# Two attention blocks on one core: three score banks, two maxima banks, and reciprocals by way of DRAM

## What was changed

There are three banks for the scores, taken in turn, and two for the maxima. For 26 of the 32 heads (`far`: all but the last head of every iteration, and not the last three of the last iteration) the reciprocal takes another way: ScalarE copies the denominators to SBUF, a transfer spreads four rows of them over 128 partitions of 8 columns, VectorE inverts those, a second transfer writes the result to DRAM, and a third brings it back to `rden`, repeated over the rows. Product and split of these heads move to the head after the next one. The other heads keep the two halves of the reciprocal.

```diff
-MAXBANKS = 3
+MAXBANKS = 2
+SCOREBANKS = 3
...
+DEN_COPY_AT, INVERT_COLUMNS_AT = (4, 0), (5, 1)
+FAR_NORMALIZE_AT, FAR_HIGH_OUT_AT, FAR_LOW_OUT_AT = (1, 1), (2, 0), (2, 1)
+DEN_COLS = 1024 // 128
...
+LAST_SCORES = UNITS * (HEADS * ITERS - 2)
...
+def far(i, h):
+    return h != HEADS - 1 and not (i == ITERS - 1 and h >= HEADS - 3)
+
+def head_back(i, h, back):
+    n = HEADS * i + h - back
+    return (n // HEADS, n % HEADS) if n >= 0 else None
...
+        den_rows = sb("den_rows", [P, TQ])
+        den_cols = sb("den_cols", [P, DEN_COLS])
+        inverse_cols = sb("inverse_cols", [P, DEN_COLS])
+        inverse = nc.dram_tensor("inverse_denominators", (T,), F32, kind="Internal").ap()
...
-        score_t = [bank(f"score_t{u}") for u in range(HALVES)]
+        score_t = [bank(f"score_t{r}") for r in range(SCOREBANKS)]
...
         def score_bank(i, h, c, u):
-            return score_q[u] if no_maxima(i, h) and c % 2 else score_t[u]
+            s = UNITS * (HEADS * i + h) + HALVES * c + u
+            if s < LAST_SCORES:
+                return score_t[s % SCOREBANKS]
+            return [*(score_t[(LAST_SCORES + r) % SCOREBANKS] for r in range(SCOREBANKS)), score_q[0]][(s - LAST_SCORES) % 4]
...
+            def denominators_to_columns(i, h):
+                n = fars_before(i, h)
+                sp.wait_ge(den_copied, n + 1)
+                wait(sp, cols_done, n)
+                sp.dma_start(den_cols[:, :], den_rows[0:P:D, :].rearrange("j (p e) -> j p e", e=DEN_COLS)).then_inc(den_in, 16)
+
+            def inverse_to_rows(i, h):
+                n = fars_before(i, h)
+                sp.wait_ge(cols_done, n + 1)
+                wait(sp, rden_in, 16 * n)
+                sp.dma_start(inverse.rearrange("(p e) -> p e", e=DEN_COLS), inverse_cols[:, :]).then_inc(inverse_out, 16)
+
+            def inverse_back(i, h):
+                n = fars_before(i, h)
+                sp.wait_ge(inverse_out, 16 * (n + 1))
+                wait(sp, product_done, HEADS * i + h)
+                sp.dma_start(rden[:, :], inverse.rearrange("(j o t) -> j o t", j=QUARTERS, o=1).broadcast_to((QUARTERS, D, TQ))
+                             ).then_inc(rden_in, 16)
...
+            def copy_denominators(i, h):
+                n = fars_before(i, h)
+                act.wait_ge(den_mm, HEADS * i + h + 1)
+                wait(act, den_in, 16 * n)
+                nc.scalar.copy(den_rows[:, :], acc[h % 2][:, TQ:2 * TQ]).then_inc(den_copied, 1)
...
+            def invert_columns(i, h):
+                n = fars_before(i, h)
+                dve.wait_ge(den_in, 16 * (n + 1))
+                wait(dve, inverse_out, 16 * n)
+                nc.vector.reciprocal(inverse_cols[:, :], den_cols[:, :]).then_inc(cols_done, 1)
...
             def product(i, h):
-                dve.wait_ge(rden_done, 2 * (n + 1))
+                if far(i, h):
+                    dve.wait_ge(rden_in, 16 * (fars_before(i, h) + 1))
+                else:
+                    dve.wait_ge(rden_done, 2 * (nears_before(i, h) + 1))
...
-            if h > 0 or not first:
-                done = (i, h - 1) if h > 0 else (i - 1, HEADS - 1)
+            done = head_back(i, h, 2)
+            if done and far(*done):
+                if (c, u) == FAR_NORMALIZE_AT:
+                    product(*done)
+                if (c, u) == FAR_LOW_OUT_AT:
+                    head_out_low(*done)
+            done = head_back(i, h, 1)
+            if done and far(*done):
+                if (c, u) == INVERT_COLUMNS_AT:
+                    invert_columns(*done)
+            elif done:
...
             def score(i, h, c, u):
-                    back = 2 if no_maxima(i, h) and UNITS * n + HALVES * c > start else 1
-                    wait(pe, exp_done, UNITS * n + HALVES * (c - back) + u + 1)
+                    wait(pe, exp_done, s - (4 if s > LAST_SCORES + 3 else SCOREBANKS) + 1)
```

More of the change, by code:

```diff
@@ L260, in attention_blocks @@
         rden_done = sem("rden_done")
+        den_copied = sem("den_copied")
+        den_in = sem("den_in")
+        cols_done = sem("cols_done")
+        inverse_out = sem("inverse_out")
+        rden_in = sem("rden_in")
         head_done = sem("head_done")
@@ L272, in wait, with fars_before, nears_before @@
                 eng.wait_ge(s, value)
+        def fars_before(i, h):
+            return sum(far(a, b) for a in range(ITERS) for b in range(HEADS) if HEADS * a + b < HEADS * i + h)
+        def nears_before(i, h):
+            return HEADS * i + h - fars_before(i, h)
         def head_rows(h):
@@ L298, in last_bank @@
         def last_bank(k):
-            return [score_q[2], score_t[1], score_q[0], score_q[1]][k]
+            return [score_q[1], *score_t][k]
         def score_bank(i, h, c, u):
-            return score_q[u] if no_maxima(i, h) and c % 2 else score_t[u]
+            s = UNITS * (HEADS * i + h) + HALVES * c + u
+            if s < LAST_SCORES:
+                return score_t[s % SCOREBANKS]
+            return [*(score_t[(LAST_SCORES + r) % SCOREBANKS] for r in range(SCOREBANKS)), score_q[0]][(s - LAST_SCORES) % 4]
         def no_maxima(i, h):
@@ L347, in proj_bank @@
         def proj_bank(k, prologue):
-            return [*score_t, *acc, *score_t, *acc, *acc][k] if prologue else misc
+            return [*score_t[:2], *acc, *score_t[:2], *acc, *acc][k] if prologue else misc
         def bank_before(k):
@@ L450, in body @@
                         shift(i + 1, 0)
+                    done = head_back(i, h, 2)
+                    if done and far(*done):
+                        regroup(*done)
+                    done = head_back(i, h, 1)
+                    if done and far(*done):
+                        denominators_to_columns(*done)
+                        inverse_to_rows(*done)
+                    elif done:
+                        regroup(*done)
                     if h == HEADS - 1 and not last:
                         take_values(i, 0)
[L453 to L461, removed]
+                    if done and far(*done):
+                        inverse_back(*done)
                     if last and h == 3:
@@ L665, in body @@
                                             normalize(i + 1, half, (i + 1) % IMAGES, a)
-                            if (c, u) == HIGH_OUT_AT and (h > 0 or not first):
-                                head_out_high(*((i, h - 1) if h > 0 else (i - 1, HEADS - 1)))
+                            done = head_back(i, h, 2)
+                            if (c, u) == FAR_HIGH_OUT_AT and done and far(*done):
+                                head_out_high(*done)
+                            done = head_back(i, h, 1)
+                            if (c, u) == DEN_COPY_AT and done and far(*done):
+                                copy_denominators(*done)
+                            if (c, u) == HIGH_OUT_AT and done and not far(*done):
+                                head_out_high(*done)
                             if (c, u) == ((FIRST_TRANSPOSE_AT, 1) if first and h == 0 else EVAC_MAX_AT):
@@ L962, in score @@
                     pe.wait_ge(shift_in[h % 2], 16 * (4 * i + h // 2 + 1))
-                start = UNITS * (HEADS * ITERS - 2)
-                if no_maxima(i, h) and UNITS * n + HALVES * c == start + HALVES:
+                s = UNITS * n + HALVES * c + u
+                if s == LAST_SCORES + 3:
                     pe.wait_ge(max_red, UNITS * HEADS * ITERS)
                 else:
-                    back = 2 if no_maxima(i, h) and UNITS * n + HALVES * c > start else 1
-                    wait(pe, exp_done, UNITS * n + HALVES * (c - back) + u + 1)
+                    wait(pe, exp_done, s - (4 if s > LAST_SCORES + 3 else SCOREBANKS) + 1)
                 nc.tensor.matmul(score_bank(i, h, c, u)[:, :], k_stack[0:SHIFT + 1, slot, P * c:P * c + P],
```

## What the kernel has to compute

```python
# x: (2, 256, 32, 32); two blocks in a row, 8 heads of 32 channels, 1024 tokens
def _L1_conv_ref(x, qkv_w, qkv_b, proj_w, proj_b):
    qkv = jnp.einsum('oc,bct->bot', qkv_w, xf) + qkv_b[None, :, None]
    ...
    scores = jnp.einsum('bthe,bThe->bhtT', q, k) / jnp.sqrt(jnp.float32(EMB))
    attn = jax.nn.softmax(scores, axis=-1)
    out = jnp.einsum('bhtT,bThe->bthe', attn, v)
    ...
    out = jnp.einsum('oc,bct->bot', proj_w, out) + proj_b[None, :, None]
x = x + _L0_conv_ref(_gn(x), ...)      # _gn: group normalization, 32 groups
x = x + _L1_conv_ref(_gn(x), ...)      # _L0_conv_ref is the same with separate Wq, Wkv, Wp
```

## Where the time went without the edit

| what | value |
|---|---|
| median of 3 runs | 578.52 us (577.58 to 580.22) |
| the profiled execution's own time | 577.68 us |
| its span in the profile | 575.9 us |
| TensorE busy | 551.5 us (96%) |
| VectorE busy | 461.3 us (80%) |
| ScalarE busy | 345.6 us (60%) |
| GpSimd busy | 473.0 us (82%) |
| starts of two neighbouring score matmuls, nothing waiting (230.17 and 230.41 us) | 0.24 us apart |
| ScalarE's copy of 128x256 out of PSUM (at 206.12 us) | 0.37 us |
| a transfer `attn<-head_out` of 64 KB, issue to landing, median | 2.0 us |

### One profiled run, no edit

One profiled execution on the slowest core, in us unless ns is written; L12 is line 12 of the kernel. 1 busy time (PEld: TensorE's weight loads), 2 busy tenths in 40 slices (PEclk: granted clock), 3 DMA queues, 4 the chain that ended last, 5 costly groups with the idle time before them and its releaser, 6 DMA issues.

```text
span 575.9 us, 11307 instructions
## 1 busy us (share of the span) xinstructions
PE 551.5 (96%) x4182; PEld 341.4 (59%) x4182; DVE 461.3 (80%) x797; ACT 345.6 (60%) x668; POOL 473.0 (82%) x231
## 2 busy tenths in 40 slices
PE   8999898999999999999999999999999999999996
PEld 7865454667656564566766565466665666555454
DVE  5789987887787897778778898778778778887786
ACT  4526557756665556756666555866666555665772
POOL 3608888899999998989999998988999999989600
PEclk9999999999999999999999999999999999999999
DMA  8450133322244322223332422332223432432002
GB/s 301 98 124 18 38 74 75 75 46 55 53 106 111 75 55 64 46 59 75 75 74 82 98 54 64 74 74 63 58 43 96 111 74 57 91 107 61 20 20 92
DMA packets 23878, 43.74 MB, mean 76 GB/s; under 512 B 5968, under 2 KB 14416, under 8 KB 23824
## 3 DMA queue, kind: packets, MB, share of 16 engines
q1 hardware_dynamic: 23728, 42.89, 31.4%
q10 hardware_dynamic: 96, 0.13, 0.1%
HBM read 4.33 MB, written 2.10 MB: 11 GB/s over the span
## 4 chain that ended last, share of the span: by engine, by line
PE 72%; DVE 14%; POOL 6%; ACT 3%; issue 2%; DMA 1%; DVEq 0%; ACTq 0%; POOLq 0%
PE score_q L991 19%; PE acc L1017 18%; PE score_t L971 15%; PE misc L1045 10%; DVE max_part L716 7%; POOL psums L549 6%; PE acc L1034 4%; DVE rden L736 4%; ACT probs L655 2%; PE acc L1045 1%; ACT xn_hi L607 1%; DVE qk L835 1%; PE score_q L971 1%; DVE acc L744 1%; DMA xs<-in_x 1%
## 5 line engine op out<-in xcount | busy, mean ns | idle before, releaser
L716 DVE TENSOR_REDUCE max_part<-score_q 128x1 f32<-128x512 f32 x512 | 329.5, 677 | 93.2 <-PE score_q L991 92.6
L655 ACT ACTIVATE probs<-score_t 128x512 f32<-128x512 f32 x496 | 280.0, 598 | 191.2 <-PE score_t L971 188.2
L549 POOL TENSOR_TENSOR psums<-psums,probs 128x1024 f32<-128x1024 f32 x154 | 367.2, 2385 | 20.8 <-ACT probs L655 0.7
L991 PE MATMUL score_q<-k_stack,q_stack 96*128 96x512 f32 x512 | 218.9, 432 | 10.2 <-DVE max_part L716 9.3
L971 PE MATMUL score_t<-q_stack,k_stack 97*128 97x512 f32 x496 | 201.6, 408 | 5.3 <-ACT probs L655 5.2
L991 PEld LDWEIGHTS score_q<-k_stack,q_stack 96*128 96x128 f32 x512 | 96.1, 189 | 86.0 <-DVE max_part L716 35.5
L1017 PE MATMUL acc<-probs,v_now 128*32 128x256 f32 x2048 | 137.2, 385 | 0.0
L971 PEld LDWEIGHTS score_t<-q_stack,k_stack 97*128 97x128 f32 x496 | 93.9, 189 | 38.8 <-ACT probs L655 25.8
L549 POOL TENSOR_TENSOR psums<-probs 128x1024 f32<-128x1024 f32 x30 | 71.6, 2385 | 31.5 <-ACT probs L655 29.1
L1017 PEld LDWEIGHTS acc<-probs,v_now 128*32 128x32 f32 x2048 | 53.5, 109 | 63.9 <-issue 38.3
L736 DVE RECIPROCAL rden<-acc 128x128 f32<-128x128 f32 x62 | 58.5, 946 | 1.8 <-PE acc L1034 1.8
(11 more groups left out here) (138 smaller groups left out, 415.1 us busy)
## 6 DMA issues: line engine op xcount, KB each, us to landing
q_stack<-qk_hi SPq DMA_DIRECT2D x62, 128.0 KB, 2.3
k_stack<-qk_hi SPq DMA_DIRECT2D x62, 128.0 KB, 2.4
attn<-head_out SPq DMA_DIRECT2D x124, 64.0 KB, 2.0
q_stack<-qk SPq DMA_DIRECT2D x31, 128.0 KB, 2.4
k_stack<-qk SPq DMA_DIRECT2D x31, 128.0 KB, 2.4
v_now<-v_next SPq DMA_DIRECT2D x6, 512.0 KB, 3.1
xs<-in_x SPq DMA_DIRECT2D x4, 512.0 KB, 6.2
out<-xs SPq DMA_DIRECT2D x8, 256.0 KB, 2.3
```

Of the source, the lines that this page charges most:

```text
L549: nc.gpsimd.tensor_tensor(total, probs[:, 0, :] if a == 1 else total, probs[:, a, :], ALU.add).then_inc(sum_done, 1)
L655: nc.scalar.activation(probs[:, c, HALF * u:HALF * u + HALF], score_bank(i, h, c, u)[:, :], ACT.Exp, scale=SCALE).then_inc(exp_done, 1)
L716: nc.vector.tensor_reduce(max_part[:, h % 2, piece:piece + 1], score_q[(UNITS * h + k) % MAXBANKS][:, :], AX_X, ALU.max, negate=True).then ...
L991: nc.tensor.matmul(score_q[g % MAXBANKS][:, :], q_stack[0:PARTS, slot, P * c:P * c + P], k_stack[0:PARTS, slot, HALF * u:HALF * u + HALF], ...
```

## Forecast, written ahead of the run

TensorE, running its queue in order, was taken to set the time, with gains only where it stands still. The terms 10 + 8 - 9 gave 9 us less, about 569.5 us, between 559 and 580.

## Timing with the edit

The edit cost 0.98% of the run time.

The changed kernel took 583.87 us (median of 5 runs, 583.4 to 586.23) against 578.52 us before: a ratio of 1.0098, 95% interval 1.007 to 1.0126. It is 5 us slower, where 9 us less were forecast.

What follows compares the result with a forecast made beforehand.

Steps and rivals of the forecast that it cites:

- The reciprocals' 4% of the chain of waits: VectorE: 52 of 62 reciprocal halves leave; half of their 23 us counted as won, projections covering the rest: 10 us less.
- The third score bank wins half of ScalarE's 17 us: Scores behind ScalarE's exponentials and normalization: a third bank removes about half of the 17 us of waits, 8 us less.
- The third maximum of a pair waits 0.3 us: Chunk pairs without projections: with two banks the third maximum waits for the first one's reduction, 9 us more over 32 pairs.
- The way to the other side: VectorE stands at the small reciprocal for its transfer, holding TensorE: 1 us in 26 heads, near 585 us; slower given 0.23.

## Afterwards

### Why the prediction was wrong

**The main cause.** The prediction gave 9 us less; the kernel became 5 us slower. The bank taken from the maxima costs 13.6 us (the transfers with two banks for each use, 588.73 us, against the transfers with three banks for the maxima, 575.12 us), more than the two gains together: 4.9 us by the third score bank (588.73 to 583.87 us) and 3.75 us by the transfers, that is by the reciprocals by way of DRAM (578.87 us before, 575.12 us with them alone). 13.6 - 4.9 - 3.75 is 5 us, the measured loss; the sum closes by construction, as the times between enter it twice, and the sizes belong to this order of steps. By the starts of the exponentials 7.5 of the 13.6 us arise ahead of the fifth head of the first iteration, 2.4 us in the third heads of the second and third iteration, and 1.6 us in three heads without projections in the last.

**Step by step.** The prediction had three terms and each was off: by 6.25, 3.1 and 4.6 us in the order below. None of them alone, put right, makes the kernel slower; two together do.

- *The reciprocals' 4% of the chain of waits, 23 us, count half, since projections cover the rest in most heads: 10 us won.* The reason was right, the half was a guess and the largest miss: 3.75 us. In heads with projections nothing changed (17.62 to 17.61 and 17.03 to 17.04 us for the fifth and sixth head of the first iteration). 1.9 us came back in the second head of all (17.67 to 15.80 us), where VectorE was busy 16.5 of 17.7 us before. What the last head of an iteration gained (16.06 to 15.25 us) the next one lost again (17.06 to 17.85 us): there the matmul of the denominators waits for GpSimd's sums, 0.95 us at 179.87 us in the kernel with the transfers alone. A share of the chain said on which line time lay, not how much of it would go with the line.
- *The third score bank wins half of ScalarE's 17 us: 8 us.* The mechanism is as the prediction said: a score matmul no longer waits behind an exponential that the normalization delayed (weight loads' waits 25.8 to 3.3 us). Only the size was off, 4.9 us, since the normalization sits in one head of eight and in three of four iterations.
- *The third maximum of a pair waits 0.3 us, in some 32 pairs without projections: 9 us lost.* Here the mechanism failed and not only the size, 13.6 us: the price was put in the wrong place and taken too low. A pair of chunks without projections costs less than half of what was said: in the last iteration, where a head is four such pairs, two banks for each use in place of three for the maxima make 14.79 to 15.32 us and 15.20 to 15.77 us, about 0.14 us a pair. The cost lies where VectorE's queue is full. In the first iteration the maxima run ahead at more than one in a step, and VectorE sets the pace: in the second head it was busy 14.6 of 15.8 us with the transfers and three banks for the maxima, and the head took 18.5 us with two. The changed kernel with three banks for maxima in that iteration alone took 578.69 us, 5.2 us less than the whole change. In the third heads of the second and third iteration, with the residual, the statistics and now the product ahead of the reductions, two banks let the delay through (16.96 us with three banks for the maxima and the transfers, 18.18 us in the changed kernel); what the product, which the change moved there, adds to it was not tried by itself.

How a bank less slows the engine that empties the banks is seen in the first iteration. When TensorE turns to the values for about 1 us, VectorE goes on with what lies ready; with two banks it runs dry sooner. VectorE's timeline in the changed kernel (start, duration of the merged reductions, and idle before them):

```profile
59.53 3.99 DVE L789 TENSOR_REDUCE max_part<-score_q 128x1 f32<-128x512 f32 x6 [0.97 <-PE score_q L1081]
...
64.44 3.33 DVE L789 TENSOR_REDUCE max_part<-score_q 128x1 f32<-128x512 f32 x5 [0.84 <-PE score_q L1081]
```

and in the kernel with the transfers and three banks for the maxima, at the same place:

```profile
56.13 3.68 DVE L785 TENSOR_REDUCE max_part<-score_q 128x1 f32<-128x512 f32 x6 [0.48 <-PE score_q L1078]
...
60.33 3.08 DVE L785 TENSOR_REDUCE max_part<-score_q 128x1 f32<-128x512 f32 x5 [0.45 <-PE score_q L1078]
```

Six reductions take 3.99 us in place of 3.68, and the idle time ahead of them is 0.97 in place of 0.48 us: 0.8 us for one pair of chunks.

The Trainium skill, "Perfetto Trace Analysis", section "Identifying Performance Opportunities", says that a gap repeating on the engine that should be saturated can mean too few PSUM buffers for the next tile; this trace agrees, with 0.97 and 0.84 us ahead of VectorE's reductions where a third bank left 0.48 and 0.45 us.

**The way to the other side.** The prediction's strongest rival was VectorE standing for the denominators' transfer, 1 us in each of 26 heads: 585 us. That sum left out the prediction's own 9 us for the maxima; 26 us on top of its 569.5 us would be 595.5 us. So it is luck that the time (583.87 us) came close to 585 us, and it came there for another reason. With the small reciprocal reading a constant, so that the wait of 7.5 us was gone, the kernel took 584.12 us. VectorE then stood longer for the maxima's matmuls instead, 128.5 in place of 119.1 us, so the wait had lain in time in which VectorE had nothing else to do. The likely reason, argued from the order of the program, is that the reductions of that pair come ahead of the small reciprocal, and about 1 us of matmuls with the values follows on TensorE.

**What the two parts do to each other.** With the reciprocals left on VectorE the change of banks alone costs 23.5 us (602.42 against 578.87 us), with the transfers 8.75 us (575.12 to 583.87 us). So the transfers are worth 3.75 us with three banks for maxima and 18.5 us with two; of the latter up to 8.6 us are a halved clock, an estimate from the granted clock in the windows of the kernel with the banks alone. The two parts share VectorE's queue, and here their prices could not be summed one by one.

**What stays open.** Some of the 3.75 us may be clock and not work. Of the kernel before, six of the sixteen executions beside these runs show a granted clock of 0.997 or more and 577.01 to 577.74 us, ten show 0.994 or less and 578.58 to 582.12 us; all seven with the transfers alone show 0.996 or more. Against the six, the transfers win about 2 us, and the whole change (0.997 in its median execution) costs about 6.6 us; the profiled executions of the kernel before and of the one with the transfers alone (0.998 and 0.996) differ by 2.7 us of span. The main cause stands either way. Why the second and third iteration lose 0.4 us in their first heads beside the 0.8 us that the transfers bring there was not tried by itself. Nor was it tried whether the scores' bank could pay with the third heads' statistics placed elsewhere.

### What to carry to other kernels

Before a buffer is moved from one stream to another, look for the stretch where its consumer sets the pace (here the first iteration, VectorE), not at the average stretch, and count the price there. A line's share of the chain of waits is not what removing the line gives; here 23 us in the chain became 3.75 us. To judge a change of two parts, time each alone: the useful half of this one, the transfers, makes the kernel faster by itself (575.12 against 578.87 us).

### What the runs showed of the hardware that was not expected

TensorE's clock fell in a kernel that kept the engine busy 94% of its span. With the banks alone the granted clock went from full speed (2.4 GHz) to half of it (1.2 GHz) between 230 and 235 us, after a stretch in which TensorE was busy 4.01 of 5 us and which ended in a stand of 1.30 us for a maximum, and again between 370 and 375 us, behind a stand of 1.29 us and in a stretch in which it was busy 3.71 of 5 us; the stretches of 5 us show 0.73 and 0.58, then 0.73, 0.50 and 0.75. In the changed kernel, whose waits for maxima are nearly as long in total (77.6 against 88.7 us at the weight loads) but reach 0.69 us at a matmul at most in that head, the clock stayed at 1.00 there.

The Trainium skill, "TensorE: Matmul & The Clock Gate", section "A second HAM failure mode: psum-queue depth-cycling", tells of a bf16 kernel in which short idle times between groups of matmuls that cycle through PSUM banks made the clock fall and rise again. The run with the banks alone agrees in so far as its clock fell to 0.50 between 375 and 380 us and rose again; it is not shown that this is the same cause. The changed kernel shows that nearly as much waiting in shorter pieces need not do it.

A reciprocal of 128x8 out of SBUF took 198 ns on VectorE, one of 128x128 out of PSUM 946 ns, and two of the latter did what one of the former does for a head, so spreading the same denominators over the partitions made the instruction itself cheap; what the way over DRAM then costs is room in time, as the run with the small reciprocal two steps later showed (588.48 us, with VectorE waiting 15.3 us for the last transfer).
